# A selective-scan layer between two expert layers: work of the scan's head and of three states' inputs moved between engines

## The chip, the cores and the metric

The kernel runs on one core of a Trainium2 chip. The metric is device microseconds of one execution, the median of three runs. TensorE (PE), VectorE (DVE), ScalarE (ACT), GpSimd (POOL) and SyncE (SP, which here only issues DMAs) run their own instruction streams and meet at semaphores. SBUF and PSUM are the two on-chip memories; GpSimd works on SBUF tiles only in this kernel, and matrix products land in PSUM.

## The reference

8192 tokens (16 sequences of 512) of width 128 go through a mixture-of-experts layer, two selective-scan (Mamba) layers, and a second mixture-of-experts layer. Cut to what matters:

```python
# expert layer (twice): normalise, gate, top 2 of 32 experts, at most 615 rows each
he = gelu(xe @ w1 + b1);  ye = he @ w2 + b2;  y = sum over the token's two slots of w * ye
# scan layer (twice), for each sequence; e runs over 256 channels, n over 16 states
xc = silu(conv4(h @ in_x) + cb);  z = h @ in_z
dt, B, C = split(xc @ xp_w);      dt = softplus(dt @ dtp_w + dtp_b)
dA[n]  = exp(dt * A[:, n])                 # "power" of state n
dBu[n] = (dt * xc) * B[n]
h[n]_t = dA[n]_t * h[n]_(t-1) + dBu[n]_t   # scan over the 512 steps
y = sum_n h[n] * C[n] + xc * D;   out = (y * silu(z)) @ out_w
```

## The kernel before

The program has three stages with a barrier between them: an expert layer (`emit_moe`, f = 0), the scan layers (`emit_attention`), and an expert layer again (f = 1).

**Expert layer.** First comes routing, in 8 chunks of 1024 tokens (`step(c, ...)`). DVE takes mean and variance (L386, L390); GpSimd turns them into scale and shift in four small instructions (`norm_scalars`, L505 to L510, one of them a power); ACT normalises (L298), PE makes the gate's logits (L351), DVE picks experts and slots (L424 to L481), and GpSimd scatters the 1024 rows to their two slots in DRAM with 16 indirect DMAs (L530). The order on each engine is the order of the code. SP issues the loads of X with the fills that clear the slots between them (`fill_with`). Then the 32 experts run: PE multiplies by w1 in four pieces (L656), ACT takes the GELU of each (L681), PE transposes the next expert's rows (L645) and multiplies by w2 (L666), DVE adds the bias, GpSimd scatters the results (L731). Then DVE combines the two results of each token (L799).

**Scan layers.** One unit is one sequence of one layer: 32 units, one after the other. The 256 channels are two halves (h) of 128 partitions, so a state's tile is 128 x 2 x 512. Unit u's loop runs over the 16 states n. For each, ACT makes dA (L1204) into a ring of 8 SBUF tiles; DVE makes dt\*x\*B (tile DBX, L1264) from DTX and the broadcast row Bb, and scans (L1269), each once per half; GpSimd multiplies the state by the broadcast row Cb (L1336); PE adds it into Y in PSUM with an identity matrix (L1434). DTX and DBX lie in PSUM, dA, H, Bb and Cb in SBUF. A scan has two tensor inputs:

```python
v_.tensor_tensor(DBX[:, h, :], DTX[:, h, :], Bb[:, s, :], ALU.mult)
v_.tensor_tensor_scan(H[:, n % RH, h, :], dA[:, n % RA, h, :], DBX[:, h, :], ...)
```

H is a ring of 8 too, so DVE may be 8 states ahead of PE. Unit u+1's head (normalise, transpose, convolution and projections on PE, evictions and softplus pieces on ACT, sums on GpSimd) is woven into unit u's loop: `EVICT_AT`, `MAKE_AT`, `PROJECT_AT`, `LOST_AT`, `MASK_AT` and `SUM_AT` are the state numbers after which an engine does such a piece. On DVE, `mask_log` (L1236) takes part in softplus after state 11 and waits for ACT's logarithm; `gate` (L1242, Y times silu(z), which ends unit u-1) follows state 1 of unit u and waits for PE's last sum. On GpSimd, `lost_part` (L1304, L1306), `sum_dt` (L1314) and `make_dtx` (L1321) work on whole tiles.

Of the kernel before, what the change touches and what calls it, by code (L numbers as in the profile page):

```python
# [6 lines left out]
I32 = mybir.dt.int32  # L7
# [63 lines left out]
def emit_moe(nc, f, T, E, CAP, F, x_src, mix, out_dst, ln_dst, w, scratch, consts, named_sem, packs=None):  # L71
# [25 lines left out]
    with top:  # L97
# [31 lines left out]
        x_loaded = [sem("x_loaded0"), sem("x_loaded1")]  # L129
# [8 lines left out]
        pool_rln = sem("pool_rln")  # L138
        zeros_ready = sem("zeros_ready")
# [25 lines left out]
        with ExitStack() as c1:  # L165
# [42 lines left out]
            neg_mean = sb1("neg_mean", [P, 2, CT])  # L208
            if f == 0:
# [12 lines left out]
                per = -(-len(fills) // (NCH - 1))  # L222
                fill_with = {c: fills[(c - 1) * per:c * per] for c in range(1, NCH)}
# [12 lines left out]
            def steps(fori, step):  # L236

                last = NCH // 2 - (1 if mix is None else 2)
                for par in range(2):
                    step(par, 0, par)  # L240
                with fori(1, last) as j:
                    for par in range(2):
                        step(2 * j + par, j, par)
                for c in range(2 * last, NCH):
                    step(c, c // 2, c % 2)
# [5 lines left out]
            with nc.Block() as block:  # L251
                @block.sync
                def _(sp):
                    for c in range(NCH):
                        j, par = c // 2, c % 2
                        if mix is not None:
                            if c >= 2:
                                sp.wait_ge(r_seen, c - 1)
                            sp.dma_start(R[:, c * CT:(c + 1) * CT, :], r_v[c]).then_inc(r_loaded[par], 16)
                        if c >= 2:  # L260
                            sp.wait_ge(x_seen, c - 1)
                        sp.dma_start(X[:, c * CT:(c + 1) * CT, :], x_v[c]).then_inc(x_loaded[par], 16)
                        if c == 0:
                            sp.dma_start(gate_w[:], w["gate_w"]).then_inc(gw_loaded, 16)
                            sp.dma_start(gate_b[:], w["gate_b"].partition_broadcast(P)).then_inc(gb_loaded, 16)
                            if mix is not None:
                                sp.dma_start(nw_b[:], nw.partition_broadcast(P)).then_inc(nwb_loaded, 16)
                                sp.dma_start(nb_b[:], nb.partition_broadcast(P)).then_inc(nwb_loaded, 16)
                        if f == 0 and c > 0:
                            if c == 1:  # L270
                                sp.wait_ge(zeros_ready, 3)
                            for dst, z, src, filled in fill_with[c]:
                                sp.dma_start(dst[z], src[:]).then_inc(filled, 16)
                    sp.dma_start(b1[:], w["b1"]).then_inc(b1_loaded, 16)
                    sp.dma_start(b2[:], w["b2"].partition_broadcast(P)).then_inc(b2_loaded, 16)
                    for par in range(2):
                        load_w1(sp, par, par)
                        load_w2(sp, par, par)
                    if f == 0:
                        sp.wait_ge(y_filled, 128)  # L280
                        sp.wait_ge(xe_filled[1], 80)

                @block.scalar
                def _(act):
# [49 lines left out]
                    steps(act.Fori, step)  # L334
# [32 lines left out]
                def _(dve):  # L367
# [13 lines left out]
                    def statistics(src, st, dst, st_done, done, used, c, j, par):  # L381

                        if not (isinstance(j, int) and j == 0):
# [8 lines left out]

                    def residual_part(c, j, par):
# [4 lines left out]
                    def mix_and_statistics(c, j, par):  # L398
                        own_wait(dve, spare_d, x_loaded[par], 16 * j + 16)
# [14 lines left out]
                        statistics(X, stats, mv, x_stats, mv_done, pool_ln, c, j, par)  # L414
                        dve.sem_inc(x_seen, 1)

# [150 lines left out]
        with ExitStack() as c2:  # L567
# [40 lines left out]
            with nc.Block() as block:  # L608
                @block.sync
                def _(sp):  # L610
# [8 lines left out]
                    def step(e, jj, q):  # L619
                        par = q % 2  # L620
                        if within(e, 2):
# [5 lines left out]
                            own_wait(sp, spare_s, y_ready, e + 1)  # L627
                            load_w2(sp, e + 2, par)
# [10 lines left out]
                def _(pe):  # L639
# [7 lines left out]

                    def step(e, jj, q):
# [10 lines left out]
                        if within(e, 1):  # L659
                            transposes(e + 1, *after(jj, q))  # L660
                        pe.wait_ge(g_ready, 2 + KF * e + KF)
                        pe.wait_ge(w2_loaded[par], 16 * j + 16)
                        pe.wait_ge(y_copied, e + 1)
                        for s, (at, n) in enumerate(SLOTS):
                            for k in range(KF):
                                ins = nc.tensor.matmul(Y[0:n, s * D:(s + 1) * D], hT[:, par, k, at:at + n],  # L666
                                                       w2[:, par, k, :], start=(k == 0), stop=(k == KF - 1))
                        ins.then_inc(y_ready, 1)

                    transposes(0, 0, 0)  # L670
                    experts(pe.Fori, step)

# [18 lines left out]
                def _(dve):  # L691
# [12 lines left out]
                    def step(e, jj, q):  # L704
                        if within(e, 1):
                            copy_tokens(e + 1, *after(jj, q))
# [9 lines left out]

                    dve.sem_inc(xt_copied, 1)
# [5 lines left out]
                    experts(dve.Fori, step)  # L723

# [213 lines left out]
def emit_attention(nc, T, L, D, packs, r_dram, consts, named_sem):  # L938
# [11 lines left out]
    RB, RC, RA, RH = 4, 4, 8, 8  # L950
    HEADS = 8


    BANK = (0, 1, 0, 1, 0, 0, 1, 0)
# [4 lines left out]
    bc_dram = nc.dram_tensor("bc_rows", (2, 2 * NST, L), F32).ap()  # L959

    top = ExitStack()
    with top:
# [24 lines left out]
        minus_one = sb("minus_one", [P, 1])  # L987
        dblT = sb("dblT", [NX, L])
# [4 lines left out]
        Cb = sb("Cb", [P, RC, L])  # L993
        Y = top.enter_context(nc.psum_tensor("Y_a", [P, EH, L], F32))
# [8 lines left out]
        C_loaded = [sem(f"C_loaded{i}") for i in range(RC)]  # L1003
        bc_stored = sem("bc_stored")
# [16 lines left out]
        dtx_ready = sem("dtx_ready")
        dA_ready = sem("dA_ready")
# [14 lines left out]
        def more(u):  # L1037

            return not isinstance(u, int) or u + 2 < NU

        def units(fori, head0, body, tail_last):


            def one(u, par, layer):
                body(u, par, layer, not (isinstance(u, int) and u == 0), not (isinstance(u, int) and u == NU - 1))

            head0()
# [501 lines left out]
```

## Time and profile before

| what | value |
|---|---|
| median of 3 runs (lowest, highest) | 3365.19 us (3364.87, 3366.42) |
| the profiled execution: its own time, its span | 3362.53 us, 3360.8 us |
| first expert layer: routing / experts / combining, about | 241 / 359 / 72 us |
| scan layers: first head / 32 units | 51 / 1969 us (61.5 us a unit) |
| second expert layer: routing / experts / combining, about | 263 / 342 / 64 us |

All further times are those of the profiled execution, counted from the start of its span. "Busy" counts an engine's compute instructions; two that overlap count once. A row's "idle before" is how long the engine had nothing running just before it, and behind the arrow stands what ended that.

### The profile page before, as it was taken

The numbers are of one execution on the slowest core, as the hardware profiler recorded it, in microseconds if no ns is written. First come the engines' busy times: TensorE is split into PE (matmuls) and PEld (weight loads), VectorE is DVE, ScalarE is ACT, GpSimd is POOL, SyncE is SP. The second block draws the span as 40 slices with busy tenths as digits, with TensorE's granted clock in tenths as the row PEclk, the third lists the DMA queues.
The fourth block names the chain that finished last, engine by engine and source line by source line (L and its number), as shares of the span: only waits on it lengthen the run. The fifth ranks groups of instructions, "written<-read, shape, count | busy, mean of one in ns | idle before, by whom it ended". The sixth has DMA issues, their size and how long they took to land. (4 is left out here: it accounts for less than half of the span.)

```text
span 3360.8 us, 35775 instructions
## 1 busy us (share of the span) xinstructions
PE 2329.5 (69%) x8112; PEld 1243.4 (37%) x8112; DVE 2311.3 (69%) x3939; ACT 1660.2 (49%) x2484; POOL 2294.0 (68%) x1493
## 2 busy tenths in 40 slices
PE   2318998057787887877877878878778612279991
PEld 1206776023333332333333333333333212157770
DVE  4522111649999999999999999999999966411114
ACT  2313232356666676676666666766666433223320
POOL 4764656237778778778787787787787747745661
PEclk9999999568899998998999999989999955589995
DMA  8613333724444544444444444444444432033335
GB/s 292 191 41 112 97 101 84 200 84 144 148 157 143 156 154 140 159 148 151 153 153 146 155 147 156 153 143 155 145 155 150 133 98 92 22 81 103 100 95 156
DMA packets 402337, 452.92 MB, mean 135 GB/s; under 512 B 47588, under 2 KB 253088, under 8 KB 399968
## 3 DMA queue, kind: packets, MB, share of 16 engines
q1 hardware_dynamic: 361632, 420.75, 40.8%
q0 software_dynamic: 30720, 24.63, 2.7%
q10 hardware_dynamic: 9856, 6.29, 0.6%
q14 instruction: 105, 0.86, 0.1%
q8 instruction: 24, 0.39, 0.0%
HBM read 375.18 MB, written 88.83 MB: 138 GB/s over the span
## 5 line engine op out<-in xcount | busy, mean ns | idle before, releaser
L1336 POOL TENSOR_TENSOR Hst<-Hst,Cb 128x1024 f32<-128x1024 f32 x512 | 1200.9, 2355 | 397.3 <-DVE Hst L1269 392.8
L1434 PE MATMUL Y_a<-Hst,ident 128*128 128x512 f32 x2048 | 1060.0, 661 | 349.5 <-POOL Hst L1336 349.5
L1269 DVE TENSOR_TENSOR_SCAN Hst<-dA,DBX 128x512 f32<-128x512 f32 x1024 | 1188.3, 1201 | 1.3 <-ACT dA L1204 1.3
L1434 PEld LDWEIGHTS Y_a<-Hst,ident 128*128 128x128 f32 x2048 | 408.3, 208 | 961.7 <-POOL Hst L1336 530.5
L1264 DVE TENSOR_TENSOR DBX<-DTX,Bb 128x512 f32<-128x512 f32 x1024 | 652.7, 684 | 19.0 <-issue 11.7
L1204 ACT ACTIVATE dA<-dt,lt 128x511 f32<-128x511 f32 x1024 | 656.9, 711 | 14.5 <-ACT dblT L1129 13.4
L731 POOL DMA_INDIRECT y_rows<-ye,rows_out x320 | 392.6, 1227 | 305.7 <-DVE ye L712 227.7
L681 ACT ACTIVATE hT<-H,b 128x615 f32<-128x615 f32 x256 | 198.0, 774 | 437.0 <-PE H L656 436.8
L530 POOL DMA_INDIRECT xe_slots<-xn,sidx x256 | 257.4, 1005 | 109.5 <-issue 96.8
L666 PE MATMUL Y<-w,hT 128*128 128x128 f32 (+1 forms) x2560 | 301.5, 277 | 27.8 <-ACT hT L681 27.8
L656 PE MATMUL H<-xeT,w 128*128 128x512 f32 (+1 forms) x1024 | 299.2, 444 | 8.8 <-ACT hT L681 6.8
L666 PEld LDWEIGHTS Y<-w,hT 128*128 128x128 f32 (+1 forms) x2560 | 288.1, 187 | 41.6 <-ACT hT L681 33.0
L697 DVE COPY xeT<-XT 128x615 f32<-128x615 f32 x64 | 51.1, 798 | 349.5 <-PE XT L645 349.5
L709 DVE TENSOR_TENSOR ye<-Y,b 128x512 f32<-128x512 f32 x64 | 44.3, 692 | 278.7 <-PE Y L666 278.7
L1365 PE MATMUL HB_a<-hT_a,pk 128*128 128x512 f32 x512 | 231.3, 594 | 0.0
L656 PEld LDWEIGHTS H<-xeT,w 128*128 128x128 f32 x1024 | 167.1, 193 | 137.3 <-issue 125.0
L1164 ACT COPY DTX<-dtx 128x1024 f32<-128x1024 f32 x32 | 32.5, 1017 | 248.6 <-DVE DBX L1264 241.2
L1127 ACT COPY xc<-HB_a 128x512 f32<-128x512 f32 x64 | 37.5, 586 | 229.4 <-PE HB_a L1365 229.4
L1365 PEld LDWEIGHTS HB_a<-hT_a,pk 128*128 128x128 f32 x512 | 97.7, 191 | 124.0 <-issue 123.5
L346 PE MATMUL PT<-ident,xg 128*128 128x128 f32 x128 | 31.5, 427 | 124.7 <-ACT xg L298 124.7
L645 PE MATMUL XT<-ident,xe 128*128 128x128 f32 (+1 forms) x320 | 45.3, 274 | 96.2 <-DMA xe<-xe_slots 96.2
L358 PE MATMUL POS<-counts,ones_b 128*128 128x256 bf16 x16 | 6.3, 394 | 150.6 <-DVE counts L448 150.6
(137 smaller groups left out, 2464.1 us busy)
## 6 DMA issues: line engine op xcount, KB each, us to landing
Bb<-bc_rows SPq DMA_DIRECT2D x512, 256.0 KB, 3.7
Cb<-bc_rows SPq DMA_DIRECT2D x512, 256.0 KB, 3.4
w<-in_w SPq DMA_DIRECT2D x128, 256.0 KB, 2.9
xe_slots<-empty SPq DMA_DIRECT2D x10, 1983.4 KB, 24.0
xe<-xe_slots SPq DMA_DIRECT2D x64, 258.0 KB
yk<-y_rows SPq DMA_DIRECT2D x32, 512.0 KB, 6.3
y_rows<-zeros SPq DMA_DIRECT2D x8, 1024.0 KB, 14.5
r_head<-r SPq DMA_DIRECT2D x32, 256.0 KB, 3.7
```

The costliest lines, as they stand in the source:

```text
L530: nc.gpsimd.indirect_dma_start(out=xe_dram, in_=xn[:, par, k, t, :], in_offset=None, out_offset=bass.IndirectOffsetOnAxis(ap=sidx[:, par, ...
L656: ins = nc.tensor.matmul(H[:, k % 2, a:b], w1[:, par, k * P:(k + 1) * P], xeT[:, par, a:b], start=True, stop=True)
L666: ins = nc.tensor.matmul(Y[0:n, s * D:(s + 1) * D], hT[:, par, k, at:at + n], w2[:, par, k, :], start=(k == 0), stop=(k == KF - 1))
L681: nc.scalar.activation(hT[:, par, k, :], H[:, k % 2, 0:CAP], ACT.Gelu, bias=b1[:, bass.ds(e * KF + k, 1)]).then_inc(g_ready, 1)
L697: nc.vector.tensor_copy(xeT[:, par, 0:CAP], XT[:, 0:CAP]).then_inc(xt_copied, 1)
L731: nc.gpsimd.indirect_dma_start(out=y_rows, in_=ye[0:n, q, s, :], in_offset=None, out_offset=bass.IndirectOffsetOnAxis(ap=rows_out[0:n, q, ...
L1204: ins = nc.scalar.activation(dA[:, n % RA, h, 1:], dt[:, par, h, 1:], ACT.Exp, scale=late[:, layer, a:a + 1])
L1264: v_.tensor_tensor(DBX[:, h, :], DTX[:, h, :], Bb[:, s, :], ALU.mult).then_inc(dbu, 1)
L1269: v_.tensor_tensor_scan(H[:, n % RH, h, :], dA[:, n % RA, h, :], DBX[:, h, :], 0.0, ALU.mult, ALU.add).then_inc(scanned, 1)
L1336: g_.tensor_tensor(H[:, n % RH], H[:, n % RH], Cb[:, s, :].unsqueeze(1).to_broadcast([P, EH, L]), ALU.mult).then_inc(h_times_c, 1)
L1365: ins = mm(ps, W[:, w, o:o + P], hT[:, i:i + L], start=(i == 0), stop=(i == DC - 1))
L1434: ins = mm(Y[:, h, :], ident[:], H[:, n % RH, h, :], start=False, stop=(n == NST - 1))
```

## The change

In the scan layers:

- A unit's head is spread over the loops of two units before it and the start of its own: one table of places for each engine, where a negative number is a state of the unit before the last and 16 and more a state of the unit's own loop. The gate follows state 3 instead of 1.
- For the states 4, 8 and 13 (`BY_POOL`) GpSimd makes dt\*x\*B for both halves in one instruction, from SBUF (dtx) into SBUF (DS), with rows Bs that are loaded at the unit's start. DVE's scans of these states read dA and DS, both in SBUF; the other 13 states are as before.
- Softplus: the sum that gives dt moves from GpSimd to DVE (`sum_dt`, in the place of `mask_log`); ACT applies silu straight from PSUM, and loads the table that holds exp and log by an explicit instruction.

In the expert layers:

- f = 0: scale and shift of a chunk are made by DVE, in 13 small instructions (a bit-level first guess and three Newton steps), not by GpSimd. f = 1 keeps GpSimd's.
- The loads of X go up to four chunks ahead and before the fills.
- PE does the products with w2 of expert e-1 between the products with w1 of expert e, and w2 is loaded one expert later.

Core of the diff:

```diff
+    STATS_AT, AGGR_AT, GATE_AT, SUM_AT = -9, -8, 3, 12
+    SCALARS_AT, LOST_AT, DTX_AT = -9, 9, 12
+    NORM_AT, HT_AT, SILU_X_AT, SILU_Z_AT, RESIDUAL_AT, DBL_AT, PARTS_AT, EXP_AT, LN_AT, DTX_COPY_AT = -2, 1, 8, 10, 13, 10, 13, 13, 13, 18
+    XT_AT, CONV0_AT, CONV1_AT, Z0_AT, Z1_AT, PROJECT_AT, XPROJ_AT, DTPROJ_AT = -5, -4, -4, -3, -1, 1, 0, 2
+    BY_POOL = (4, 8, 13)
+    PRODUCT_AT = {15: 4, 21: 8, 18: 13}
-    MAKE_AT = {0: (3,), 1: (4,), 4: (5,), 6: (6, 7)}
-    PROJECT_AT = 3
-    LOST_AT, MASK_AT, SUM_AT = 10, 11, 12
-    EVICT_AT = {4: (0,), 5: (1, 2), 7: (3,), 8: (4,), 10: (5,), 12: (6, 7)}
...
+            Bs = sb("Bs", [P, NP, L])
+            DS = sb("DS", [P, NP, EH, L])
...
+        def step(u, par, n, layer, pieces):
+            pieces(u, par, n + NST, layer_of(u, layer))
+            pieces(u + 1, 1 - par, n, layer_of(u + 1, layer))
+            if exists(u + 2):
+                pieces(u + 2, par, n - NST, layer_of(u + 2, layer))
...
+                    for i, n in enumerate(BY_POOL):
+                        own_wait(sp, spare_s, ds_made, NP * u)
+                        sp.dma_start(Bs[:, i, :], bc_dram[par, n].partition_broadcast(P)).then_inc(Bs_loaded[i], 16)
...
-                    v_.scalar_tensor_tensor(w1p[:], w1p[:], 1.0, HB[:], ALU.is_gt, ALU.mult).then_inc(masked, 1)
+                    v_.scalar_tensor_tensor(dt[:, q], HB[:], neg_ln_one[:, 0:1], rel[:], ALU.add, ALU.add
+                                            ).then_inc(dt_ready, 1)
...
+                            i = BY_POOL.index(n)
+                            own_wait(dve, spare_d, ds_made, NP * u + PRODUCT_ORDER[i] + 1)
+                            dve.wait_ge(reduced, NST * u + n + 1)
+                            dve.wait_ge(dA_ready, NST * u + n + 1)
+                            for h in range(EH):
+                                v_.tensor_tensor_scan(H[:, n % RH, h, :], dA[:, n % RA, h, :], DS[:, i, h, :],
+                                                      0.0, ALU.mult, ALU.add).then_inc(scanned, 1)
...
-                def sum_dt(v, q):
-                    g_.tensor_tensor(dt[:, q], rel[:], w1p[:], ALU.add).then_inc(dt_ready, 1)
+                def make_dbx(v, n):
+                    i = BY_POOL.index(n)
+                    own_wait(pool, spare_p, dtx_made, v + 1)
+                    own_wait(pool, spare_p, scanned, EH * (NST * v + n + 1))
+                    pool.wait_ge(Bs_loaded[i], 16 * v + 16)
+                    g_.tensor_tensor(DS[:, i], dtx[:], Bs[:, i, :].unsqueeze(1).to_broadcast([P, EH, L]),
+                                     ALU.mult).then_inc(ds_made, 1)
...
+                            if k == 2 and within(e, 1):
+                                transposes(e + 1, *after(jj, q))
+                            if k in BETWEEN and not (isinstance(e, int) and e == 0):
+                                results(e - 1, *((jj, q - 1) if q else (jj - 1, RO - 1)), BETWEEN[k])
...
-                        if within(c, 2):
+                        if mix is not None and within(c, 2):
                             token_scalars(c + 2, j + 1, par)
```

The order of instructions shows three of these places. A scan is printed there as SCALAR_TENSOR_TENSOR with its inputs behind the arrow. DVE, before, states 2 to 5 of a unit (any unit's; the gate has passed):

```order
L1264 TENSOR_TENSOR DBX<-DTX,Bb 128x512 x2
L1269 SCALAR_TENSOR_TENSOR Hst<-dA,DBX 128x512 x2
L1264 TENSOR_TENSOR DBX<-DTX,Bb 128x512 x2
L1269 SCALAR_TENSOR_TENSOR Hst<-dA,DBX 128x512 x2
L1264 TENSOR_TENSOR DBX<-DTX,Bb 128x512 x2
L1269 SCALAR_TENSOR_TENSOR Hst<-dA,DBX 128x512 x2
L1264 TENSOR_TENSOR DBX<-DTX,Bb 128x512 x2
L1269 SCALAR_TENSOR_TENSOR Hst<-dA,DBX 128x512 x2
```

DVE, changed, states 2 to 5 of the second unit:

```order
L1386 TENSOR_TENSOR DBX<-DTX,Bb 128x512 x2
L1392 SCALAR_TENSOR_TENSOR Hst<-dA,DBX 128x512 x2
L1386 TENSOR_TENSOR DBX<-DTX,Bb 128x512 x2
L1392 SCALAR_TENSOR_TENSOR Hst<-dA,DBX 128x512 x2
L1361 TENSOR_TENSOR yb<-Y_a,zs 128x1024
L1400 SCALAR_TENSOR_TENSOR Hst<-dA,DS 128x512 x2
L1386 TENSOR_TENSOR DBX<-DTX,Bb 128x512 x2
L1392 SCALAR_TENSOR_TENSOR Hst<-dA,DBX 128x512 x2
```

State 4 has lost its two products, its two scans stand back to back, and the gate stands ahead of them. GpSimd, before, from state 11 on of a unit's loop:

```order
L1304 TENSOR_TENSOR u<-ux,u 128x1024
L1306 TENSOR_TENSOR rel<-rel,u 128x1024
L1336 TENSOR_TENSOR Hst<-Hst,Cb 128x1024 x2
L1314 TENSOR_TENSOR dt<-rel,w1p 128x1024
L1321 TENSOR_TENSOR dtx<-dt,xc 128x1024
L1336 TENSOR_TENSOR Hst<-Hst,Cb 128x1024
```

GpSimd, changed, from state 10 of a unit to state 5 of the next:

```order
L1474 TENSOR_TENSOR Hst<-Hst,Cb 128x1024 x3
L1447 TENSOR_TENSOR dtx<-dt,xc 128x1024
L1474 TENSOR_TENSOR Hst<-Hst,Cb 128x1024 x3
L1455 TENSOR_TENSOR DS<-dtx,Bs 128x1024
L1474 TENSOR_TENSOR Hst<-Hst,Cb 128x1024 x3
L1455 TENSOR_TENSOR DS<-dtx,Bs 128x1024
L1474 TENSOR_TENSOR Hst<-Hst,Cb 128x1024 x3
L1455 TENSOR_TENSOR DS<-dtx,Bs 128x1024
```

The sum for dt is gone and three whole-tile products have come: state 4's after state 15 of the unit before, state 13's after state 2, state 8's after state 5. PE in the experts, changed, one expert in the loop (H is the product with w1, Y that with w2, of the expert before):

```order
L715 MATMUL H<-xeT,w_0 128x512
L715 MATMUL H<-xeT,w_0 128x103
L700 MATMUL Y<-w_0,hT 128x128 x8
L715 MATMUL H<-xeT,w_0 128x512
L715 MATMUL H<-xeT,w_0 128x103
```

Before, all 20 products Y stood behind the four H products and the transposes of the same expert; now eight stand behind the second H product, eight behind the third, four behind the fourth.

## Rows read from the trace of the kernel before

**Rows 1.** The page: span, and busy time of each engine.

```profile
span 3360.8 us, 35775 instructions
...
PE 2329.5 (69%) x8112; PEld 1243.4 (37%) x8112; DVE 2311.3 (69%) x3939; ACT 1660.2 (49%) x2484; POOL 2294.0 (68%) x1493
```

**Rows 2.** Stages: window, length, busy time of each engine, clock, DMA.

```profile
0.00:241.00 241.00, 51.31 (x216) 42.72 (x216) 96.40 (x353) 52.08 (x105) 154.63 (x179) 1.00 0.55 176
241.00:600.00 359.00, 314.17 (x1952) 242.19 (x1952) 61.46 (x166) 100.52 (x130) 196.27 (x160) 0.97 0.36 97
...
723.00:2692.00 1969.00, 1582.68 (x3744) 668.30 (x3744) 1859.72 (x2351) 1287.04 (x1863) 1539.29 (x756) 0.93 0.47 149
```

**Rows 3.** Groups by line: busy us, mean ns, idle before.

```profile
L1336 POOL TENSOR_TENSOR Hst<-Hst,Cb 128x1024 f32<-128x1024 f32 x512 | 1200.9, 2355 | 397.3 <-DVE Hst L1269 392.8 <-POOL h_nmr L1298 4.0
L1269 DVE TENSOR_TENSOR_SCAN Hst<-dA,DBX 128x512 f32<-128x512 f32 x1024 | 1188.3, 1201 | 1.3 <-ACT dA L1204 1.3
...
L1242 DVE TENSOR_TENSOR yb<-Y_a,zs 128x1024 f32<-128x1024 f32 x32 | 39.1, 1222 | 46.5 <-PE Y_a L1434 46.0
L1236 DVE SCALAR_TENSOR_TENSOR w1p<-w1p,HB_a 128x1024 f32<-128x1024 f32 x32 | 39.1, 1221 | 75.8 <-ACT HB_a L1158 75.8
```

**Rows 4.** DVE in order of time in one unit: start, us.

```profile
1507.35 1.22 DVE L1236 SCALAR_TENSOR_TENSOR w1p<-w1p,HB_a 128x1024 f32<-128x1024 f32 x1 [1.46 <-ACT HB_a L1158]
1508.49 1.29 DVE L1264 TENSOR_TENSOR DBX<-DTX,Bb 128x512 f32<-128x512 f32 x2
1509.69 2.32 DVE L1269 TENSOR_TENSOR_SCAN Hst<-dA,DBX 128x512 f32<-128x512 f32 x2
1511.93 1.27 DVE L1264 TENSOR_TENSOR DBX<-DTX,Bb 128x512 f32<-128x512 f32 x2
...
1531.36 1.22 DVE L1242 TENSOR_TENSOR yb<-Y_a,zs 128x1024 f32<-128x1024 f32 x1 [2.26 <-PE Y_a L1434]
```

**Rows 5.** GpSimd in order of time in the same unit.

```profile
1523.66 9.28 POOL L1336 TENSOR_TENSOR Hst<-Hst,Cb 128x1024 f32<-128x1024 f32 x4 [0.17 <-POOL h_nmr L1298]
...
1539.51 2.36 POOL L1336 TENSOR_TENSOR Hst<-Hst,Cb 128x1024 f32<-128x1024 f32 x1 [1.05 <-DVE Hst L1269]
```

**Rows 6.** DVE and GpSimd in order of time, routing of f = 1.

```profile
2730.76 1.23 DVE L404 TENSOR_TENSOR rn<-rn,nw_b 128x1024 f32<-128x1024 f32 x1 [0.20 <-ACT rn L290]
2731.06 1.03 POOL L505 TENSOR_SCALAR var_eps<-r_mv 128x8 f32<-128x8 f32 x1 [0.32 <-POOL nmr L510]
2732.02 1.22 DVE L407 TENSOR_TENSOR rn<-rn,nb_b 128x1024 f32<-128x1024 f32 x1
2732.17 1.17 POOL L506 TENSOR_SCALAR neg_mean<-r_mv 128x8 f32<-128x8 f32 x1
```

**Rows 7.** GpSimd's power and DVE beside it, routing of f = 0.

```profile
42.25 1.67 POOL L508 TENSOR_TENSOR rstd<-var_eps,neg_half 128x8 f32<-128x8 f32 x1
...
42.45 0.42 DVE L431 TENSOR_TENSOR eq<-L,top_l 128x256 f32<-128x256 f32 x1
```

**Rows 8.** Routing of f = 0 in order of time, GpSimd and DVE.

```profile
53.98 1.21 POOL L530 DMA_INDIRECT xe_slots<-xn,sidx  x1 [9.67 <-issue]
55.49 0.98 POOL L530 DMA_INDIRECT xe_slots<-xn,sidx  x1 [0.30 <-issue]
...
74.64 0.24 POOL L505 TENSOR_SCALAR var_eps<-mv 128x8 f32<-128x8 f32 x1
...
78.27 1.09 POOL L530 DMA_INDIRECT xe_slots<-xn,sidx  x1 [1.02 <-issue]
...
38.89 1.64 DVE L386 BATCH_NORM_STATS2 stats<-X 128x6 f32<-128x128 f32 x8 [24.83 <-DMA X<-in_x]
...
79.57 0.42 DVE L424 TENSOR_TENSOR L<-LG,gate_b 128x256 f32<-128x256 f32 x1 [5.03 <-PE LG L351]
```

**Rows 9.** Waits in the experts of f = 0, then f = 1: us, times, longest.

```profile
PE Y L666 <- ACT hT L681: 13.5, 31, 0.9
...
PE Y L666 <- ACT hT L681: 13.2, 30, 0.9
```

More of the change, by code:

```diff
@@ L234, in emit_moe, with steps @@
                 r_nmr = sb1("r_nmr", [P, 2, CT])
[L236 to L244, printed above, removed]
+            def steps(step):
+                for c in range(NCH):
                     step(c, c // 2, c % 2)
@@ L272, in _ @@
+                    if f == 0:
+                        sp.wait_ge(zeros_ready, 3)
+                    for c in range(2, NCH):
+                        if f == 0:
                             for dst, z, src, filled in fill_with[c]:
                                 sp.dma_start(dst[z], src[:]).then_inc(filled, 16)
+                        if mix is not None:
+                            load_r(c)
+                        if c + 2 >= XA and c + 2 < NCH:
+                            load_x(c + 2)
@@ L715, in step @@
                             bias[0:LAST], ALU.add).then_inc(y_copied, 1)
+                    def step(e, jj, q):
+                        if within(e, 1):
+                            copy_tokens(e + 1, *after(jj, q))
+                        if not (isinstance(e, int) and e == 0):
+                            add_bias(e - 1, (q - 1) % RO)
                     dve.sem_inc(xt_copied, 1)
@@ L1035, in emit_attention, with exists, over, units @@
         r_units = r_dram.rearrange("l (u t p) d -> (l u) p t d", p=P, t=CT)
[L1037 to L1047, printed above, removed]
+        def exists(v):
+            return not isinstance(v, int) or 0 <= v < NU
+        def over(v, least):
+            return not isinstance(v, int) or v >= least
+        def units(fori, body):
             for layer in range(NL):
@@ new lines, in silu_z, with evict_residual @@
+                def silu_z(v, q):
+                    for h in range(EH):
+                        act.wait_ge(z_made, EH * v + h + 1)
+                        if h == 0 and over(v, 2):
+                            act.wait_ge(yb_ready, v - 1)
+                        nc.scalar.activation(zs[:, q, h, :], HB[:, 1 - h, :], ACT.Silu).then_inc(z_ready, 1)
+                def evict_residual(v):
+                    act.wait_ge(out_ready, v + 1)
+                    nc.scalar.copy(r_tail[:].rearrange("p t d -> p (t d)"), HB[:, 0, :]).then_inc(r_ready, 1)
@@ L1280, in tail_last, with pieces @@
-                def tail_last():
-                    gate(NU - 1, 1)
-                units(dve.Fori, head0, body, tail_last)
+                def pieces(v, q, p, w):
+                    if p == GATE_AT and over(v, 2):
+                        gate(v - 2, q)
+                    if exists(v):
+                        if p == STATS_AT and over(v, 2):
+                            statistics(v)
+                        if p == AGGR_AT and over(v, 2):
+                            aggregate(v)
+                        if p == SUM_AT:
+                            sum_dt(v, q)
@@ L1285, in _ @@
+                aggregate(1)
+                start(pieces)
+                units(dve.Fori, body)
+                gate(NU - 1, 1)
             @block.gpsimd
@@ L1338, in body @@
                                          ALU.mult).then_inc(h_times_c, 1)
[L1339 to L1347 removed]
+                        step(u, par, n, layer, pieces)
+                pool.sem_inc(h_times_c, RC)
+                norm_scalars(0)
+                norm_scalars(1)
+                start(pieces)
+                units(pool.Fori, body)
             @block.tensor
```

580 lines of the change are left out of this document (318 added, 262 removed).

## The prediction

> **What bounds the kernel now.** I read the page first: over the whole span no engine is busy for more than 70% [rows 1], so the average says nothing, and the stages have to be looked at one by one. In the 1969 us of the 32 units DVE is busy for 1859.7 us, 94%; GpSimd for 1539.3, PE for 1582.7, ACT for 1287.0 [rows 2]. A unit takes 1969/32 = 61.5 us, of which DVE works 58.1 and waits 3.4. The groups say for what: 46.5 us in all before the gate, for PE's last sum, and 75.8 before `mask_log`, for ACT's logarithm [rows 3]. In order of time a state costs DVE 1.20 us for its two products and 2.24 for its two scans (1508.49 to 1509.69 to 1511.93); once in the unit shown it waits 1.46 us before `mask_log` and once 2.26 before the gate [rows 4]. GpSimd mostly waits for DVE: after a state's scan it idles for 1.05 us before it multiplies, and where it has fallen behind it does four tiles in 9.28 us, 2.32 each [rows 5]. So the scan stage is bound by DVE, with two waits a unit on top.
>
> Routing of f = 0 is bound by GpSimd: from one chunk's first scatter to the next (53.98 to 78.27) pass 24.3 us, of which the stretch from 74.64 to 78.27 is the norm's scalars and the way back to scattering, while DVE waits 5.03 us a chunk [rows 8]. In the experts PE is busy for 314 of 359 us [rows 2], and its one regular wait is that for the last GELU, 13.5 and 13.2 us in all in the two layers [rows 9].
>
> **The change part by part.** *DVE in a unit.* Three states lose their two products, 3 x 1.20 = 3.6 us: 58.1 - 3.6 = 54.5 us. The gate stays, two states later: PE has 4 x 3.4 us instead of 2 x 3.4 to finish the last sums, more than the 2.26 us that were short. `sum_dt` is a 128x1024 instruction with one PSUM input like `mask_log` (1221 ns), so the exchange costs nothing; it stands after state 12 instead of 11 and the softplus pieces come earlier on ACT, so the 75.8 us of waiting should go. With nothing else, a unit would take 54.5 us and about 1 of waits.
>
> *GpSimd in a unit.* It worked 48.1 us (1539.3/32). The sum goes and three whole-tile products come; all have the shape of Hst<-Hst,Cb, 2355 ns [rows 3], so 2 x 2.36 = 4.7 us more: 52.8 us. By itself that still fits under 54.5, with no room: an engine that idled a quarter of the time is now within 2 us of DVE.
>
> *The two together.* A scan from dA and DS has two SBUF inputs, and it is new that such an instruction of DVE runs beside a long one of GpSimd. The trace of before has the nearest case in routing of f = 1 [rows 6]. A GpSimd instruction that takes 0.24 us elsewhere [rows 8] and starts at 2731.06 beside DVE's product of two SBUF tiles (2730.76 to 2731.99) takes 1.03 us and ends 0.10 after it; the next takes 1.17 and ends 0.10 after DVE's next product (2733.24). So GpSimd stands still while DVE reads two SBUF tiles. A unit has six such scans, 1.12 us apart: 6 x (1.12 + 0.10) = 7.3 us in which GpSimd does nothing, if it has work all the time: 52.8 + 7.3 = 60.1 us, more than DVE's 54.5. GpSimd becomes the bound, and DVE waits where it needs GpSimd's results: state 8's product, which stands after state 5's multiplication, the sum that `sum_dt` needs after state 12, and dtx for the next unit. Bounds: 54.5 + 1 if GpSimd is not held up at all, and the other way the case of the second rival below. I take 60.2: the row says that GpSimd is held up for the whole of DVE's instruction. Per unit 61.5 - 60.2 = 1.3 us are left, 42 us over 32.
>
> What the trace does not show is DVE behind a long GpSimd instruction. Its 0.42 us product of two SBUF tiles ran inside GpSimd's power of 1.67 us and was not longer for it [rows 7], but that instruction reads 16 elements a partition and a state's multiplication 2048. The Trainium skill ("SBUF — State Buffer", section "Who interferes with whom" and the section on SBUF's two sides) has the port pair as an exclusive lock that whichever starts first holds for the whole instruction, for a DVE instruction with two SBUF inputs against a GpSimd one that reads SBUF. Rows 6 agree with it as to GpSimd, to the 0.10 us; rows 7 do not agree with "the whole instruction". By that rule DVE would also stand behind GpSimd's 2.3 us, which is the second rival.
>
> *Head and SP.* The pieces of the head are the same in number but for ACT's copies, which go; ACT has 40.2 of 61.5 us to do (1287.0/32) and stays covered. On SP the three Bs rows are queued at the unit's start, ahead of the first Bb row and behind the last Cb row of the unit before, which waits for GpSimd's state 11. If GpSimd is late, DVE's first product waits for that Bb row; that is part of the 60.2, since DVE has 5.7 us of slack there.
>
> *Routing of f = 0.* GpSimd loses the scalars in six of eight chunks (those of the first two stood ahead of the first scatter): from 74.64 to 78.27 are 3.63 us, the ordinary gap before a scatter is 0.30, so some 3.3 us a chunk go, 20 in all. DVE's 13 small instructions (some 0.25 us each, 3.3) fit into its 5.03 us wait. X no longer stands behind the fills: DVE waited 24.83 us for it, but the first scatter also waits until the same five fills have landed, so I give 6 us (0 to 12). Together 26.
>
> *Experts.* PE has other products to do while ACT takes the last GELU: 13.5 + 13.2 = 27 us (10 to 30; the products and weight loads are the same in number). Routing of f = 1 keeps GpSimd's scalars: nothing.
>
> **The sum**, from the execution's own 3362.5 us: -42 - 26 - 27 = 3267.5. The median of before is 2.7 above that execution; I say 3268.
>
> **The rivals.** *No contention to speak of.* If DVE's scan at half its element rate leaves GpSimd enough, a unit takes 55.5 us: 6 x 32 = 192 us less, and with 53 from the expert layers 3118. Against it stand rows 6.
>
> *GpSimd's instruction holds DVE up.* Place: the two scans of a state without products. In them DVE arrives at once behind the scan before, just when GpSimd begins that state's multiplication; in rows 6 GpSimd got its turn between two DVE instructions 0.03 us apart. If it does so between the two scans, the second waits 2.3 us: 3 x 2.3 on top of 54.5 is 61.4 us. If the first scan also meets an instruction half done, 3 x 1.17 more, 64.9 us. The middle is 63.2, 1.7 a unit more than before: +54 us against -53, 3363; the ends are 3306 and 3418. It decides at 8.7 us of DVE's waits a unit (63.2 - 54.5), 1.45 us a scan: above that the kernel is slower than before, by up to 53 us. For it: the turn that GpSimd got in rows 6, and the full load on GpSimd, which leaves few gaps. Against: no row has DVE waiting for GpSimd. This is also what the skill's rule would give.
>
> *The expert layers give little.* If the w2 products between the w1 products make PE wait for its weights or for a free H bank, and the fills keep the first scatter where it was, 20 us are left of 53: 3300 with the scans as forecast.
>
> **How the numbers follow.** Chances: the forecast 0.40 (3225 to 3290, as waits for GpSimd's results vary by 1 us a unit), no contention 0.10, GpSimd holds DVE up 0.42, little from the expert layers 0.08. Before is told from no change at about 0.2%, 7 us. Of the 0.42, spread over 3306 to 3418 and more to the upper side since both waits have the same cause, 0.15 is faster, 0.07 the same, 0.20 slower; of the last case 0.05, 0.02 and 0.01. So faster 0.70, same 0.09, slower 0.21. Range: leaving out the first rival (0.10) and the slowest tenth gives 3225 to 3395; the forecast's own range is 3225 to 3290.
>
> **What would show it.** The gate's pitch gives the unit: 60 us if right, 55.5 or 63 if a rival is. The scans of L1400 as long as those of L1392 (1.2 us) and multiplications of L1474 beside them 1 us longer than the others would be the forecast; scans of 2 to 3.5 us the second rival; neither, the first. GpSimd should be over 95% busy in the units, with DVE idle before `sum_dt`, state 8's scans or the unit's first product. The scatter's pitch from chunk to chunk should be 21 us, and PE's wait for the GELU gone. Wrong it would be above all if DVE and GpSimd share SBUF in another way than rows 6 let one think.

## The result, and the profile after

The changed kernel takes 3396.82 us (median of 4 runs, 3394.68 to 3397.82) against 3365.03 us of the kernel before (4 runs, 3363.1 to 3366.42): a ratio of 1.0094, 95% interval 1.0077 to 1.0112. It is slower by 32 us; the forecast was 3268, 97 us faster, and the result lies just above the top of the range (3395).

The page of the changed kernel: span and busy time of each engine.

```profile
span 3396.1 us, 35713 instructions
...
PE 2350.8 (69%) x8112; PEld 1252.4 (37%) x8112; DVE 2460.9 (72%) x3852; ACT 1595.9 (47%) x2391; POOL 2489.5 (73%) x1525
```

DVE has lost 192 products (from 1024 to 832 on one line, below), and yet is busy for 150 us more than in [rows 1]. The stage windows say where (columns as in [rows 2]; routing of f = 0, its experts, the 32 units):

```profile
0.00:228.00 228.00, 51.31 (x216) 42.73 (x216) 114.30 (x457) 51.97 (x105) 136.67 (x147) 1.00 0.58 186
228.00:570.00 342.00, 301.94 (x1952) 238.42 (x1952) 65.21 (x170) 100.53 (x130) 196.58 (x160) 0.96 0.44 106
687.00:2751.00 2064.00, 1622.67 (x3738) 682.07 (x3736) 1985.09 (x2159) 1216.04 (x1758) 1753.30 (x820) 0.90 0.44 142
```

The units take 2064 us, 95 more. Both expert layers together take 60 us less by the same kind of windows: the last scatter of f = 0's routing ends at 226.5 instead of 238.0, and an expert takes 9.28 us instead of 10.1 in both layers. The groups by line:

```profile
L1474 POOL TENSOR_TENSOR Hst<-Hst,Cb 128x1024 f32<-128x1024 f32 x512 | 1243.0, 2441 | 212.3 <-DVE Hst L1392 145.8 <-DVE Hst L1400 61.4 <-DMA Cb<-bc_rows 1.0
L1392 DVE TENSOR_TENSOR_SCAN Hst<-dA,DBX 128x512 f32<-128x512 f32 x832 | 963.3, 1197 | 0.0
L1386 DVE TENSOR_TENSOR DBX<-DTX,Bb 128x512 f32<-128x512 f32 x832 | 527.5, 678 | 67.8 <-DMA Bb<-bc_rows 62.3 <-ACT DTX L1279 5.5
L1400 DVE TENSOR_TENSOR_SCAN Hst<-dA,DS 128x512 f32<-128x512 f32 x192 | 462.6, 2448 | 0.0
...
L1353 DVE SCALAR_TENSOR_TENSOR dt<-HB_a,neg_ln_one,rel 128x1024 f32<-128x1024 f32 x32 | 40.1, 1253 | 27.6 <-POOL rel L1440 27.6
L1361 DVE TENSOR_TENSOR yb<-Y_a,zs 128x1024 f32<-128x1024 f32 x32 | 38.9, 1216 | 14.0 <-PE Y_a L1574 13.8
...
L1447 POOL TENSOR_TENSOR dtx<-dt,xc 128x1024 f32<-128x1024 f32 x32 | 103.9, 3248 | 1.5 <-DVE dt L1353 1.5
```

The scans from dA and DS (L1400) take 2448 ns in the mean, those with DBX in PSUM 1197. Two of them that follow each other take 2.24 us undisturbed, 1.12 each [rows 4]. Six such scans a unit cost 462.6/32 - 6 x 1.12 = 7.7 us more than undisturbed ones. A wait of 62.3/32 = 1.95 us before a unit's first product is new; the gate's wait went down to 0.4 a unit, and the 27.6 before `sum_dt` is one wait in the first head. The sum, 54.5 + 7.7 + 1.95 + 0.4 = 64.5, is the pitch of the gates (64.49 between the 2nd and the 30th).

A scan's long duration is a wait inside the instruction, as it stands beside GpSimd in order of time. DVE, state 13's and then state 4's scans:

```profile
1508.44 1.25 DVE L1353 SCALAR_TENSOR_TENSOR dt<-HB_a,neg_ln_one,rel 128x1024 f32<-128x1024 f32 x1
1509.61 6.09 DVE L1400 TENSOR_TENSOR_SCAN Hst<-dA,DS 128x512 f32<-128x512 f32 x2
1515.63 1.26 DVE L1386 TENSOR_TENSOR DBX<-DTX,Bb 128x512 f32<-128x512 f32 x2
...
1524.73 1.30 DVE L1386 TENSOR_TENSOR DBX<-DTX,Bb 128x512 f32<-128x512 f32 x2 [2.19 <-DMA Bb<-bc_rows]
...
1540.49 3.84 DVE L1400 TENSOR_TENSOR_SCAN Hst<-dA,DS 128x512 f32<-128x512 f32 x2
```

GpSimd in the same stretch:

```profile
1506.75 7.88 POOL L1474 TENSOR_TENSOR Hst<-Hst,Cb 128x1024 f32<-128x1024 f32 x3
1514.59 3.27 POOL L1447 TENSOR_TENSOR dtx<-dt,xc 128x1024 f32<-128x1024 f32 x1
...
1539.79 2.35 POOL L1474 TENSOR_TENSOR Hst<-Hst,Cb 128x1024 f32<-128x1024 f32 x1
1544.41 2.35 POOL L1474 TENSOR_TENSOR Hst<-Hst,Cb 128x1024 f32<-128x1024 f32 x1 [2.27 <-DVE Hst L1400]
```

State 4: the first scan is ready at 1540.49, a multiplication runs from 1539.79 to 1542.14, and the pair takes 3.84 instead of 2.3 us. State 13: the first scan waits for the multiplication that is running, the next multiplication gets its turn between the two scans, and the pair takes 6.09. Over the 32 units the second scan of state 13 takes 3.3 us in every unit; those of 4 and 8 take 1.19 in the median, but 3.3 in 14 units and in 2; the first scans take 2.76 to 2.96 in the median. The shortest of all is 1.19 us, where GpSimd does nothing: reading from SBUF costs a scan nothing by itself.

### The profile page after: what moved, and what is told of

Read it like the earlier page. It is cut to its first block and busy times, and to the rows that moved or that the text cites. A ratio compares the mean times of both kernels' runs of the same rounds, so it can differ in the third digit from the quotient of the medians.

```text
span 3396.1 us, 35713 instructions
## 1 busy us (share of the span) xinstructions
PE 2350.8 (69%) x8112; PEld 1252.4 (37%) x8112; DVE 2460.9 (72%) x3852; ACT 1595.9 (47%) x2391; POOL 2489.5 (73%) x1525
## 5 line engine op out<-in xcount | busy, mean ns | idle before, releaser
L1474 POOL TENSOR_TENSOR Hst<-Hst,Cb 128x1024 f32<-128x1024 f32 x512 | 1243.0, 2441 | 212.3 <-DVE Hst L1392 145.8
L1574 PE MATMUL Y_a<-Hst,ident 128*128 128x512 f32 x2048 | 1071.8, 667 | 234.2 <-POOL Hst L1474 234.2
L1392 DVE TENSOR_TENSOR_SCAN Hst<-dA,DBX 128x512 f32<-128x512 f32 x832 | 963.3, 1197 | 0.0
L1574 PEld LDWEIGHTS Y_a<-Hst,ident 128*128 128x128 f32 x2048 | 421.2, 215 | 844.9 <-issue 500.3
L1386 DVE TENSOR_TENSOR DBX<-DTX,Bb 128x512 f32<-128x512 f32 x832 | 527.5, 678 | 67.8 <-DMA Bb<-bc_rows 62.3
L1400 DVE TENSOR_TENSOR_SCAN Hst<-dA,DS 128x512 f32<-128x512 f32 x192 | 462.6, 2448 | 0.0
L700 PE MATMUL Y<-w,hT 128*128 128x128 f32 (+1 forms) x2560 | 318.0, 276 | 2.1 <-DVE ye L764 2.1
L1502 PE MATMUL HB_a<-hT_a,pk 128*128 128x512 f32 x512 | 229.0, 600 | 3.0 <-ACT hT_a L1220 3.0
L1455 POOL TENSOR_TENSOR DS<-dtx,Bs 128x1024 f32<-128x1024 f32 x96 | 226.6, 2360 | 0.3 <-POOL dtx L1447 0.3
L1509 PE MATMUL HB_a<-hT_a,pk 128*128 128x512 f32 x128 | 96.7, 849 | 175.1 <-ACT xc L1227 175.1
L1502 PEld LDWEIGHTS HB_a<-hT_a,pk 128*128 128x128 f32 x512 | 98.2, 192 | 128.0 <-issue 124.2
L1509 PEld LDWEIGHTS HB_a<-hT_a,pk 128*128 128x128 f32 x128 | 27.6, 245 | 216.8 <-ACT xc L1227 201.8
```

The lines of the kernel that those rows point to most:

```text
L1455: g_.tensor_tensor(DS[:, i], dtx[:], Bs[:, i, :].unsqueeze(1).to_broadcast([P, EH, L]), ALU.mult).then_inc(ds_made, 1)
L1474: g_.tensor_tensor(H[:, n % RH], H[:, n % RH], Cb[:, s, :].unsqueeze(1).to_broadcast([P, EH, L]), ALU.mult).then_inc(h_times_c, 1)
L1502: ins = mm(HB[:, 1 - h, :], W[:, w, o:o + P], hT[:, i:i + L], start=(i == 0), stop=(i == DC - 1))
L1574: ins = mm(Y[:, h, :], ident[:], H[:, n % RH, h, :], start=False, stop=(n == NST - 1))
```

## The experiments

All are variants of the changed kernel and timed against the kernel before. Pitch is the mean distance of gates from the 2nd to the 30th unit; "scan" the mean of the scans that read DS (in PSUM for e2).

| run | us | ratio to before (95%) | pitch | scan |
|---|---|---|---|---|
| before | 3365 | | 61.43 | |
| changed | 3396.8 | 1.0094 (1.0077, 1.0112) | 64.49 | 2.448 |
| e1 no products by GpSimd | 3227.4 | 0.9588 (0.9572, 0.9604) | 59.15 | |
| e2 the scans read PSUM | 3180.5 | 0.9460 (0.9441, 0.9479) | 57.85 | 1.199 |
| e3 no GpSimd work for DS | 3359.3 | 0.9979 (0.9968, 0.9989) | 63.26 | 2.261 |
| e4 GpSimd held back | 3306.3 | 0.9825 (0.9808, 0.9841) | 61.62 | 1.799 |
| e5 Bs rows behind Bb rows | 3441.8 | 1.0231 (1.0214, 1.0248) | 65.92 | 2.487 |
| e6 one state, held back | 3218.6 | 0.9569 (0.9554, 0.9585) | 58.90 | 1.207 |
| e7 two states, held back | 3192.3 | 0.9494 (0.9478, 0.9509) | 58.08 | 1.258 |
| e8 old scan layers | 3305.2 | 0.9828 (0.9811, 0.9844) | 61.44 | |
| e9 scalars back to GpSimd | 3237.9 | 0.9624 (0.9608, 0.9640) | 58.98 | |
| e10 w2 products in one block | 3233.5 | 0.9609 (0.9592, 0.9625) | 59.09 | |
| e11 two states, not held back | 3289.0 | 0.9768 (0.9752, 0.9785) | 60.96 | 2.185 |
| e12 powers beside the scans | 3193.1 | 0.9486 (0.9470, 0.9502) | 58.02 | 1.261 |

**Whose fault: the head, the load, or the scans' place (e1 to e4).** Theory 1 says that a scan with two inputs in SBUF and an instruction of GpSimd hold each other up.

e1:

```diff
-    BY_POOL = (4, 8, 13)
-    PRODUCT_AT = {15: 4, 21: 8, 18: 13}
+    BY_POOL = ()
+    PRODUCT_AT = {}
```

> GpSimd makes no dt*x*B; all 16 states take DVE's product in PSUM, the rest of the change stays. Theory 1 (two scans with both inputs in SBUF and GpSimd's instructions hold each other up, 7.7 us of DVE a unit): these scans are gone, DVE has 58.1 us of work a unit and about 1 of waits, so 58.5 to 60 a unit instead of 64.5, 3205 to 3250 us in all. Rival A (the head's new places cost the time): the unit stays at 63 or more, 3350 or more. Every scan should be 1.20 us.

Measured 3227.4 us, 59.15 a unit. Rival A falls: the head's new places and the rest of the change save 138 us, and GpSimd's products, with all that hangs on them, cost 169.

e2:

```diff
-  v_.tensor_tensor_scan(H[:, n % RH, h, :], dA[:, n % RA, h, :], DS[:, i, h, :],
+  v_.tensor_tensor_scan(H[:, n % RH, h, :], dA[:, n % RA, h, :], DBX[:, h, :],
```

> The scans of states 4, 8 and 13 read the DBX tile in PSUM, left by the state before, instead of DS; GpSimd makes DS as before, so its work and all waits stay and only the place of one input changes (the values scanned in these three states are not the right ones). Theory 1: these scans fall from a mean of 2.45 to 1.2 us, the unit from 64.5 to 56 to 58, 3130 to 3190 us. Rival B (DVE waits for GpSimd because it has too much to do): unit stays above 62, 3320 or more. Rival C (a scan from SBUF is slower by itself): the same time as theory 1 here, told apart by the next run but one.

The same three groups of the run's lines:

```profile
L1386 DVE TENSOR_TENSOR DBX<-DTX,Bb 128x512 f32<-128x512 f32 x832 | 529.6, 682 | 96.1 <-DMA Bb<-bc_rows 90.5 <-ACT DTX L1279 5.5
L1400 DVE TENSOR_TENSOR_SCAN Hst<-dA,DBX 128x512 f32<-128x512 f32 x192 | 222.5, 1199 | 0.0
...
L1474 POOL TENSOR_TENSOR Hst<-Hst,Cb 128x1024 f32<-128x1024 f32 x512 | 1197.7, 2358 | 124.9 <-DVE Hst L1392 118.8 <-DVE Hst L1400 5.2
```

With the same work on both engines the scans lose 462.6 - 222.5 = 240 us and GpSimd's multiplications 45; the span is 219.5 shorter. So the place of that one input is worth more than the whole distance between forecast and result. GpSimd's load alone (rival B) does not slow DVE.

e3:

```diff
+  v_.memset(DS[:], 0.5).then_inc(zero_pads, 1)
...
-  g_.tensor_tensor(DS[:, i], dtx[:], Bs[:, i, :].unsqueeze(1).to_broadcast([P, EH, L]),
-                   ALU.mult).then_inc(ds_made, 1)
+  pool.sem_inc(ds_made, 1)
```

> GpSimd does not make the three products (DS is filled once with 0.5, so dt*x*B of three states is left out); the scans still read two SBUF tiles. Theory 1: GpSimd has 7 us less to do, but the multiplication of the state just before still falls on these scans, which keep a mean above 1.8 us; unit 58.5 to 62.5, 3205 to 3335 us. Rival B (GpSimd's load): scans 1.2 us, unit below 58, under 3190. Rival C (SBUF input slower by itself): all six scans alike, about 2.4 us, none at 1.2.

The pitch is 63.26, above what I gave theory 1 and far above rival B: taking 7 us of work from GpSimd gives back 1.2 us a unit. DVE's scans of state 13, and GpSimd:

```profile
1499.89 1.25 DVE L1353 SCALAR_TENSOR_TENSOR dt<-HB_a,neg_ln_one,rel 128x1024 f32<-128x1024 f32 x1
1501.07 2.86 DVE L1400 TENSOR_TENSOR_SCAN Hst<-dA,DS 128x512 f32<-128x512 f32 x1
```

```profile
1498.18 7.88 POOL L1472 TENSOR_TENSOR Hst<-Hst,Cb 128x1024 f32<-128x1024 f32 x3
1506.03 3.27 POOL L1449 TENSOR_TENSOR dtx<-dt,xc 128x1024 f32<-128x1024 f32 x1
```

It is the multiplications of the states just before that the scans meet. Rival C falls too: the scans are not alike. The first ones met a running GpSimd instruction in 92 of 96 cases; where 1.19, 1.76 and 1.68 us of it were left in the mean (states 4, 8, 13), these took 2.27, 2.84 and 2.76, the rest plus about 1.08. The second ones took 1.19 in the median for 4 and 8, and 3.30 for 13.

e4:

```diff
-  pool.wait_ge(scanned, EH * (NST + NST * u + n + 1))
+  late_by = 2 if n + 1 in BY_POOL else 1
+  pool.wait_ge(scanned, EH * (NST + NST * u + n + late_by))
```

> Nothing is left out; GpSimd starts the multiplication of states 3, 7 and 12 only after the second scan of the state behind (4, 8, 13). Theory 1: no multiplication can slip in between these scans, whose mean falls from 2.45 to 1.2 to 1.7 us; GpSimd starts three multiplications 2.4 us later and is the tighter engine; unit 58 to 61, 3190 to 3285 us. Rival B (GpSimd's load): the added wait makes it worse, above 64.5, over 3400.

It is faster by 90 us, with waiting added to GpSimd; of the theories above only the first gives that. It came out 20 us above my figure, since the scans' mean is 1.80: after state 12 GpSimd is a state behind, and the multiplication of state 11, which nothing holds, begins between the scans of state 13 (3.30 us in the median). The second scans of 4 and 8 are at 1.19.

**The wait before the first product (e5).**

```diff
-  for i, n in enumerate(BY_POOL):              # ahead of the loop over n
-      own_wait(sp, spare_s, ds_made, NP * u)
-      sp.dma_start(Bs[:, i, :], ...)
+  BS_LOAD_AT = {0: 4, 1: 13, 2: 8}
+  if n in BS_LOAD_AT:                          # in the loop, behind the Bb row of state n
+      i = BY_POOL.index(BS_LOAD_AT[n])
+      own_wait(sp, spare_s, ds_made, NP * u)
+      sp.dma_start(Bs[:, i, :], ...)
```

> The changed kernel with one thing moved: SP loads the Bs rows one by one behind the first three Bb rows of a unit, not all three ahead of the first. If the 62 us that DVE waits before a unit's first product come from these three transfers, most of them go: 3335 to 3370 us. If they come from GpSimd's lag (SP's queue stands at the last Cb row until GpSimd has done state 11, whatever is behind it), the wait stays and the time is above 3385 us. The scans of L1400 keep their mean of 2.45 us either way.

My first reading was wrong: it is slower by 45 us. DVE's wait for Bb rows rises from 62.3 us (32 times) to

```profile
DVE DBX L1389 <- DMA Bb<-bc_rows: 104.9, 75, 3.0
```

The time fits the second reading, but its cause does not fit the trace either. SP and DVE in the changed kernel, in order of time:

```profile
1511.43 0.32 SPq L1189 DMA_DIRECT2D Cb<-bc_rows  x1
...
1512.84 1.26 SPq L1179 DMA_DIRECT2D Bs<-bc_rows  x3
1520.34 0.32 SPq L1185 DMA_DIRECT2D Bb<-bc_rows  x1
```

```profile
1519.05 1.26 DVE L1386 TENSOR_TENSOR DBX<-DTX,Bb 128x512 f32<-128x512 f32 x2
```

The Cb row of state 15 goes out at 1511.43, when GpSimd has done state 11, and the three Bs rows follow at once; from 1518.5 to 1521 the DMA engines move nothing. SP stands at the next unit's first Bb row until 1520.34, when DVE has ended its products of state 15 (1519.05 + 1.26). The reason is in the code: a unit now loads 13 Bb rows instead of 16 into a ring of four places, so its first row needs the place of the last row of the unit before. In all 31 units that follow another this row is issued 0.03 us after the products of state 15 have ended, and 8.9 us after the Cb row; the first product starts 4.2 us later in the median, and the two scans of state 15 cover 2.2 of them.

The number of Bb rows a unit orders the runs: with 16 or 15 (before, e1, e6) the profile shows no wait of DVE for a Bb row; with 14 (e7, e11, e12) 16 to 37 us in all; with 13 (changed, e2 to e5) 62 to 105. In e5 the Bs rows go out between the first Bb rows as well, and in the unit from 1536 on the first product waits 1.77 instead of 2.19, but the second 1.10 and the third 0.23. No run changes the ring and nothing else.

**A version that uses the finding (e6, e7, e11).** e7 is the changed kernel with e4's wait, Bs rows as in e5, and

```diff
-    BY_POOL = (4, 8, 13)
-    PRODUCT_AT = {15: 4, 21: 8, 18: 13}
+    BY_POOL = (4, 8)
+    BS_LOAD_AT = {0: 4, 1: 8}
+    PRODUCT_AT = {15: 4, 18: 8}
```

e6 has state 4 alone; e11 is e7 without the wait of e4.

> GpSimd makes dt*x*B of state 4 alone, its Bs row is loaded behind the first Bb row, and GpSimd's multiplication of state 3 waits for both scans of state 4. Against the run without products DVE saves 1.2 us a unit and loses 0.2 to 0.7 in the first of two scans; theory 1 gives a unit of 58.2 to 59.0 us and 3190 to 3220 us. If a state by GpSimd costs DVE more than it saves even so, the time is above 3227 us.

> As the run with one state, with the states 4 and 8 by GpSimd (products after state 15 of the unit before and after state 2). DVE saves 2.4 us a unit and loses 0.4 to 1.4; GpSimd has 50.4 us of work and stands still for about 2 x 2.4: 55 of 57.5. Theory 1: unit 57.2 to 58.5 us, 3160 to 3205 us. If GpSimd falls behind and its multiplications slip in between the scans again, above 3227 us.

> The run with two states by GpSimd, without its one wait that holds GpSimd back: the multiplications of states 3 and 7 start as soon as their own scans are done, that is, beside the scans of states 4 and 8. Theory 1: these scans rise from 1.2 to a mean of 1.8 to 2.4 us, 2.4 to 4.8 us a unit: 3250 to 3330 us. If the wait is worth nothing: 3192.

The scans' group in e7, then in e11:

```profile
L1403 DVE TENSOR_TENSOR_SCAN Hst<-dA,DS 128x512 f32<-128x512 f32 x128 | 156.0, 1258 | 0.0
```

```profile
L1403 DVE TENSOR_TENSOR_SCAN Hst<-dA,DS 128x512 f32<-128x512 f32 x128 | 274.7, 2185 | 0.0
```

One wait, which lets GpSimd start two multiplications a unit later, is worth 97 us; 119 us of it stand in the scans. e7 is 5.1% faster than the kernel before and the fastest that computes everything. Two states by GpSimd are worth 35 us over none: DVE's work falls from 58.1 to 56.2 us a unit (1626.5 and 1574.2 us in the 28 units), its waits rise by 0.8. One state is 9 us faster than none, at the upper end of the range that I gave, and the runs of the two nearly touch (3207 to 3221 and 3221 to 3231): DVE waits in that run 43.7 us before products for nothing that the profile shows (24.3 in e1), which I have not traced.

**Does any GpSimd instruction hold a scan up (e12)?** e7, and ahead of each held multiplication

```diff
+  pool.wait_ge(scanned, EH * (NST + NST * u + n + 1))
...
+  for k in range(2):
+      g_.tensor_tensor(probe_out[:, k, :], probe_in[:], neg_half[:, 0:CT], ALU.pow).then_inc(probe, 1)
```

> The run with two states by GpSimd; ahead of each held multiplication GpSimd raises a tile of 128 x 4 to a power twice (1.04 us each where it stands alone), when the scans of states 4 and 8 begin; the results are not used. If each engine waits for the other's whole instruction, the scans rise from 1.23 to 1.6 us or more and the powers beside them to 1.5 or more. If only the time in which GpSimd reads or writes SBUF counts (it reads 8 elements a partition here, 2048 in a multiplication), the scans stay below 1.35 us, and the time within 15 us of 3192.

The scans and the powers of this run:

```profile
L1407 DVE TENSOR_TENSOR_SCAN Hst<-dA,DS 128x512 f32<-128x512 f32 x128 | 156.4, 1261 | 0.0
```

```profile
L1486 POOL TENSOR_TENSOR probe_out<-probe_in,neg_half 128x4 f32<-128x4 f32 x128 | 169.0, 1335 | 20.5 <-DVE Hst L1399 18.1 <-issue 2.4
...
L1437 POOL TENSOR_TENSOR h_rstd<-h_ve,neg_half 128x4 f32<-128x4 f32 x32 | 33.2, 1037 | 2.7
```

All 64 scans of state 8 had a power beside them, and took 1.19 to 1.21 us; the powers were stretched from 1.04 to 1.34 us in the mean, up to 2.02. So an instruction of GpSimd that runs for a microsecond and reads 8 elements a partition does not stop a scan, while it is itself held up at times: of the two powers beside state 8 the first takes 1.01 us in the median, the second 1.44. The length is not what decides: in e4 0.82 us of a multiplication were left when state 8's first scan began, and it took 1.90; here 0.88 us of a power were left for the second, and it took 1.20. Whether the kind of instruction or the number of elements that it reads makes the difference, no run separates.

**The expert layers (e8 to e10).** e8 puts the scan layers of before between the new expert layers. e9 is e1 with

```diff
-  if mix is None:
-      token_scalars(c, j, par)                  # DVE
-  if mix is not None and within(c, 2):
+  if within(c, 2):                              # GpSimd, as before
       token_scalars(c + 2, j + 1, par)
```

and e10 is e1 with `BETWEEN = {3: (0, 1, 2, 3, 4)}` for `{1: (0, 1), 2: (2, 3), 3: (4,)}`.

> The scan layers of the kernel before with the expert layers of the changed one. If the two parts add up, as the stage windows of the two profiles say (expert layers 58 us less), 3300 to 3315 us. The forecast's own terms (26 and 27) would give 3312; if the expert layers gain only in company of the new scan layers, 3340 or more.

> The kernel without products, with one part of the first expert layer undone: GpSimd makes scale and shift of a chunk of f = 0 again, the early loads of X stay. The forecast put 20 us on this part (six chunks by 3.3 us): 3240 to 3250 us against 3227. If what holds a chunk's scatter is something else by now, the time stays within 6 us of 3227.

> The kernel without products, with all 20 products by w2 of the expert before in one block behind the fourth product by w1, not in three. PE still has other work while the last GELU runs. If the wait for the GELU and the pause around it were all that the new order took away, the time stays within 6 us of 3227; if the mixing itself shortens the products (4.42 to 4.26 and 4.55 to 4.49 us an expert by the two timelines), it is 10 to 20 us longer.

e8 takes 59 us less than before, so the two parts add up: 59 less from the expert layers, 91 more from the scan layers. In e9 the last scatter ends at 237.1 instead of 226.2 and the time is 10.4 us longer: GpSimd's scalars were worth 10.4, between the two cases of the expectation. The early loads of X give about 1 (238.0 to 237.1), which is not told from noise: the same expert-layer code has its last scatter at 221.1 in e8 and at 226.5 in the changed kernel. e10 is 6 us slower than e1, at the edge of the first case, and the runs overlap (3229 to 3238, 3221 to 3231); in its trace an expert takes 9.41 us instead of 9.28 and PE still goes straight on, so most of the gain is the pause, and the mixing gives some 4 us a layer.

## Why the prediction was wrong

Of the 129 us between 3268 and 3397 the units make 137, the routing 14, and the experts -21.

**The step that failed** is "GpSimd stands still while DVE reads two SBUF tiles" taken as the whole of it, with DVE's scans left at 1.2 us ("I take 60.2: the row says that GpSimd is held up for the whole of DVE's instruction"). [rows 6] showed one side, with DVE first and GpSimd's instructions short. The runs show the other side to be the dear one: DVE lost 7.7 us a unit where I put nothing, and GpSimd, whose loss I put at 7.3, lost (1243.0 - 1200.9 + 103.9 - 75.5)/32 = 2.2 (its multiplications against [rows 3], dtx against e1). GpSimd was not the bound either: it worked 1753.3 of 2064 us, 85% and not over 95%.

I had the right mechanism as the second rival, at 0.42, with the place (between the two scans) and a price of 8.7 us of DVE's waits a unit from which it decides. What I held against it, "no row has DVE waiting for GpSimd", was true and no evidence, since no two-SBUF instruction of DVE met one of GpSimd's multiplications of whole tiles in that trace. [rows 7] was the nearest case that I had, and its instruction is a power on 16 elements a partition; e12 shows that a power beside such scans is harmless. The condition under which GpSimd slips in is also clearer now: the first scan waits for an instruction that is running, and the second waits if another one of GpSimd has come to stand behind the first scan, as at state 13.

By the Trainium skill ("SBUF — State Buffer", "SBUF: two separate sides") the one that starts first keeps the port pair for its whole instruction. For the multiplications the runs agree: 2.2 us left of one and a scan of 3.3. For a power of 128 x 4 they do not: the scans beside it stay at 1.20 us in e12.

**A second term that the sum lacked.** I let a unit's first Bb row wait for GpSimd alone ("behind the last Cb row of the unit before, which waits for GpSimd's state 11") and counted this as covered by DVE's slack under a GpSimd-bound unit. The row waits for something else, DVE's own products of state 15, since 13 rows a unit do not fit evenly into a ring of four (e5). That is 1.95 us a unit, 62 in all, for which the sum had nothing. With 7.7 it makes 9.7, and with the gate's 0.4 the 10.0 us of waits that are above the deciding 8.7. By these numbers, an estimate, the kernel would take about 3335 us without that wait, less than before: it takes both terms to make the kernel slower.

**DVE's 54.5 us and the head** were right. e2 is the "no contention" case: 57.85, of which 2.8 is the wait for Bb rows and 0.4 the gate's. The gate's wait fell from 46.5 to 14.0 us, and of the 75.8 us before `mask_log` the waits in the units went; the 27.6 left is one in the first head, which I had counted as the units'. Without GpSimd's products the spread head is worth 61.43 - 59.15 = 2.3 us a unit.

**Routing of f = 0: 11.6 us for 26.** Of the six chunks only five stand behind the first scatter, 5 x 3.3 = 16.5. One distance, from the third chunk to the fourth, is 25.5 us where the others are now 20.5 to 21.3 (24.3 before), some 4.6 more, which leaves about 12. Ahead of that chunk DVE waits 9.2 us, until 117.7, for earlier scatters to land before it makes new slots. It is one of two such waits (in the kernel before also two, 4.6 us in all):

```profile
DVE sidx L520 <- DMA xe_slots<-xn,sidx: 19.8, 2, 10.7
```

The first scatter stayed where it was (53.6 for 54.0), the lower end of the 0 to 12 that I gave X.

**Experts: 48 us for 27.** I took the wait alone, 0.42 us an expert [rows 9]. In order of time the pause was longer. PE before, then after, one expert:

```profile
404.65 0.69 PE L645 MATMUL XT<-ident,xe 128*128 128x128 f32 x5
405.76 4.71 PE L666 MATMUL Y<-w,hT 128*128 128x128 f32 x40 [0.42 <-ACT hT L681]
```

```profile
405.64 0.69 PE L687 MATMUL XT<-ident,xe 128*128 128x128 f32 x5
406.17 1.97 PE L700 MATMUL Y<-w,hT 128*128 128x128 f32 x16
```

From the transposes' start to the next product were 1.11 us and are now 0.53: beside the wait of 0.42, the next product now starts 0.16 us before the transposes' recorded end, which no row of waits counts. That is 0.58 of the 0.8 us an expert; e10 puts 0.13 of the rest on the mixing, and the last 0.1 stays open.

## What to carry to other kernels

Before work goes from DVE to GpSimd, look at where DVE's instructions find their inputs: with one of them in PSUM the two engines ran side by side without loss here (e2), and with both in SBUF each long instruction of the one stopped the other. If that cannot be had, give GpSimd a wait that keeps it from the few instructions concerned; this was worth 97 us here, though it delays GpSimd. A row in which one side waits says nothing of the opposite order: price both; here the one that met the longer instructions was the dear one. And when work moves, count again what goes through each ring of buffers: three rows fewer a unit put a load behind the last product, at 62 us.

## What the runs showed of the hardware

Two DVE scans 1.12 us apart do not keep GpSimd out: a multiplication that had been waiting got in between them every time at state 13, and was then 3.3 us long where it takes 2.36 (e3, the changed kernel). A GpSimd instruction's length does not decide whether it stops DVE: with 0.82 us of a multiplication of whole tiles left a scan took 1.90 us (e4), with 0.88 us of a power of 4 elements a partition left it took 1.20 (e12).
